# Landmark attention: query scores in four 32-row groups, values weighted straight into the transposed layout, inverses by ln and exp

## The diff under test

- `similar` multiplies 32 rows of channels at a time (two heads) in four row groups, writes four banks of 256 columns each, and uses the same four banks for every tile, so it waits for `centre` of the tile before.
- `attend` no longer has the exponentials as the stationary operand but as the moving one: 8 products with the landmark values and 8 with ones, each into a group of 32 output partitions. The result is already transposed (channels on partitions), and each channel has the sum of its head beside it. `turn_ao` and `take_aoT` fall away.
- The inverse of the sum comes from ScalarE: `Ln`, then `Exp` of its negative (`invert_sums`). `weigh` on VectorE is then one multiplication, and waits for it.
- The orders change: on VectorE `weigh` of tile s-3 stands ahead of `centre` of tile s; on ScalarE `invert_sums` of tile s-2 stands behind `exponent` of tile s; the last functions have a lag of 4 tiles.

```diff
...
-    CHAIN = 57
+    CHAIN = 41
...
@@ -253,12 +253,12 @@
         av_parts = sb("av_parts", [P, CHUNKS, P])
         av_scaled = sb("av_scaled", [P, CHUNKS, GROUP, DH])
         avc = sb("avc", [P, PAIRS, DH])
-        w2 = sb("w2", [P, PAIRS, 2, DH + 1])
+        w2 = sb("w2", [P, PAIRS, 2, DH])
+        head_ones = sb("head_ones", [P, 2, DH])
         mx1 = sb("mx1", [P, 2, HEADS])
         e1T = sb("e1T", [P, 2, PAIRS, P])
-        rd = sb("rd", [P, 2, HEADS])
-        ao = sb("ao", [P, 2, D])
-        aoT = sb("aoT", [P, 2, D])
+        rd = sb("rd", [P, 2, KD, P])
+        aoT = sb("aoT", [P, 2, KD, P])
         ps = ctx.enter_context(nc.psum_tensor("att_ps", [P, 8, 512], F32))
 
         with nc.Block() as block:
@@ -276,11 +276,13 @@
 
             @block.gpsimd
             def _(pool):
-                pool.memset(w2[:], 0.0).then_inc(s["const"], 1)
+                pool.memset(head_ones[:], 0.0).then_inc(s["const"], 1)
                 pool.wait_ge(s["const"], 1)
                 for hh in range(2):
-                    ins = pool.memset(w2[64 * hh:64 * hh + 64, :, hh, DH:DH + 1], 1.0)
-                ins.then_inc(s["batch"], 1)
+                    ins = pool.memset(head_ones[64 * hh:64 * hh + 64, hh, :], 1.0)
+                ins.then_inc(s["const"], 1)
+                pool.wait_ge(s["const"], 2)
+                pool.memset(w2[:], 0.0).then_inc(s["batch"], 1)
 
             @block.vector
             def _(dve):
@@ -479,39 +481,38 @@
 
                     need(dve, s["w2p"], b, 1, 1)
                     for hh, q in halves():
-                        ins = dve.tensor_copy(w2[q, :, hh, 0:DH],
+                        ins = dve.tensor_copy(w2[q, :, hh, :],
                                               ps[q, 0, 0:PAIRS * DH].rearrange("p (r d) -> p r d", d=DH))
                     ins.then_inc(s["w2"], 1)
 
 
                     def centre(t):
-                        base = 2 * (t % 2)
                         need(dve, s["s1"], b, 16, t + 1)
-                        sim = ps[:, base:base + 2, :].rearrange("p c (h j) -> p (c h) j", j=MARKS)
-                        link(dve.tensor_reduce(mx1[:, t % 2, :], sim, X_AXIS, ALU.max))
+                        sim = ps[:, 0:GROUP, 0:KD * P].rearrange("p g (c j) -> p g c j", j=MARKS)
+                        top = mx1[:, t % 2, :].rearrange("p (g c) -> p g c", g=GROUP)
+                        link(dve.tensor_reduce(top, sim, X_AXIS, ALU.max))
                         need(dve, s["t1"], b, 16, t - 1)
-                        dve.tensor_tensor(e1[:, t % 2, :, :], sim, mx1[:, t % 2, :, None].broadcast_to((P, HEADS, MARKS)),
+                        dve.tensor_tensor(e1[:, t % 2, :, :].rearrange("p (g c) j -> p g c j", g=GROUP), sim,
+                                          top[:, :, :, None].broadcast_to((P, GROUP, 2 * KD, MARKS)),
                                           ALU.subtract).then_inc(s["d1"], 1)
 
                     def weigh(t):
-                        need(dve, s["o"], b, 16, t + 1)
-                        o = ps[:, 6, 0:HEADS * (DH + 1)].rearrange("p (h d) -> p h d", d=DH + 1)
-                        link(dve.reciprocal(rd[:, t % 2, :, None], o[:, :, DH:DH + 1]))
-                        need(dve, s["t2"], b, 16, t - 1)
-                        dve.tensor_tensor(ao[:, t % 2, :].rearrange("p (h d) -> p h d", d=DH), o[:, :, 0:DH],
-                                          rd[:, t % 2, :, None].broadcast_to((P, HEADS, DH)), ALU.mult).then_inc(s["ao"], 1)
+                        need(dve, s["rd"], b, 16, t + 1)
+                        need(dve, s["y"], b, 16, t - 1)
+                        dve.tensor_tensor(aoT[:, t % 2, :, :], ps[:, 6, 0:D].rearrange("p (k n) -> p k n", k=KD),
+                                          rd[:, t % 2, :, :], ALU.mult).then_inc(s["aot"], 1)
 
                     def update(t):
                         i = b * BATCH_TILES + t
                         need(dve, s["y"], b, 16, t + 1)
                         need(dve, s["xb"], b, 16, t + 1)
-                        dve.tensor_tensor(sh.x[:, i, :], sh.x[:, i, :], ps[:, 7, 256:512], ALU.add).then_inc(s["xu"], 1)
+                        dve.tensor_tensor(sh.x[:, i, :], sh.x[:, i, :], ps[:, 7, 0:D], ALU.add).then_inc(s["xu"], 1)
                         need(dve, s["xu"], b, 16, t + 1)
                         ins = dve.bn_stats(sh.stats[:, i, :], sh.x[:, i, :])
                         if t == BATCH_TILES - 1:
                             ins.then_inc(s["batch"], 1)
 
-                    steps_of([(0, centre), (3, update), (2, weigh)])
+                    steps_of([(3, weigh), (0, centre), (4, update)])
                     assert links[0] == CHAIN, links[0]
 
             @block.scalar
@@ -609,12 +610,15 @@
                             act.copy(e1T[:, t % 2, 4 * k:4 * k + 4, :],
                                      ps[:, 4 + k, :].rearrange("p (r j) -> p r j", r=4)).then_inc(s["e1t"], 1)
 
-                    def take_aoT(t):
-                        need(act, s["t2"], b, 16, t + 1)
-                        need(act, s["y"], b, 16, t - 1)
-                        act.copy(aoT[:, t % 2, :], ps[:, 7, 0:D]).then_inc(s["aot"], 1)
-
-                    steps_of([(3, take_aoT), (1, take_e1T), (0, exponent)])
+                    def invert_sums(t):
+                        need(act, s["o"], b, 16, t + 1)
+                        need(act, s["aot"], b, 16, t - 1)
+                        of = rd[:, t % 2, :, :]
+                        act.activation(of, ps[:, 6, D:2 * D].rearrange("p (k n) -> p k n", k=KD), ACT.Ln).then_inc(s["ln"], 1)
+                        need(act, s["ln"], b, 16, t + 1)
+                        act.activation(of, of, ACT.Exp, scale=-1.0).then_inc(s["rd"], 1)
+
+                    steps_of([(1, take_e1T), (0, exponent), (2, invert_sums)])
 
             @block.tensor
             def _(pe):
@@ -773,17 +777,17 @@
 
 
                     def similar(t):
-                        need(pe, s["d1"], b, 16, t - 1)
+                        need(pe, s["d1"], b, 16, t)
                         for k in range(KD):
-                            for g, q in halves():
-                                ins = pe.matmul(ps[:, 2 * (t % 2) + g, k * 256:(k + 1) * 256], qT[q, k, t * P:(t + 1) * P],
-                                                klm[q, k, 4 * g:4 * g + 4, :].rearrange("p h j -> p (h j)"),
-                                                start=True, stop=True)
+                            for g in range(GROUP):
+                                q = slice(2 * DH * g, 2 * DH * (g + 1))
+                                ins = pe.matmul(ps[:, g, k * P:(k + 1) * P], qT[q, k, t * P:(t + 1) * P],
+                                                pair_of(klm, GROUP * k + g)[q, :], start=True, stop=True)
                         ins.then_inc(s["s1"], 1)
 
                     def lying_at(p):
 
-                        return 4 * (p % 4 // 2) + 2 * (p // 4) + p % 2
+                        return KD * (p % GROUP) + p // GROUP
 
                     def turn_e1(t):
                         need(pe, s["e1"], b, 16, t + 1)
@@ -796,27 +800,26 @@
 
                     def attend(t):
                         need(pe, s["e1t"], b, 32, 2 * t + 2)
-                        need(pe, s["ao"], b, 16, t)
-                        for p in range(PAIRS):
-                            ins = pe.matmul(ps[:, 6, p * 2 * (DH + 1):(p + 1) * 2 * (DH + 1)], e1T[:, t % 2, p, :],
-                                            w2[:, p, :, :].rearrange("p h d -> p (h d)"), start=True, stop=True)
+                        need(pe, s["aot"], b, 16, t)
+                        for w in range(2):
+                            for k in range(KD):
+                                to = slice((w * KD + k) * P, (w * KD + k + 1) * P)
+                                for j in range(4):
+                                    q, p = slice(32 * j, 32 * j + 32), 4 * k + j
+                                    lhsT = head_ones[:, :, :] if w else w2[:, p, :, :]
+                                    ins = pe.matmul(ps[q, 6, to], lhsT.rearrange("p h d -> p (h d)"), e1T[:, t % 2, p, :],
+                                                    start=True, stop=True)
                         ins.then_inc(s["o"], 1)
 
-                    def turn_ao(t):
-                        need(pe, s["ao"], b, 16, t + 1)
+                    def output(t):
+                        need(pe, s["aot"], b, 16, t + 1)
                         need(pe, s["xu"], b, 16, t)
                         for k in range(KD):
-                            ins = pe.transpose(ps[:, 7, k * P:(k + 1) * P], ao[:, t % 2, k * P:(k + 1) * P], sh.ident[:])
-                        ins.then_inc(s["t2"], 1)
-
-                    def output(t):
-                        need(pe, s["aot"], b, 16, t + 1)
-                        for k in range(KD):
-                            ins = pe.matmul(ps[:, 7, 256:512], aoT[:, t % 2, k * P:(k + 1) * P], wout[:, k, :],
```

(7 more changed lines are left out.)

## The computation

```python
sim1 = jnp.einsum('bhid,bhjd->bhij', q, k_l)      # 2048 rows x 64 landmarks, each head
attn1 = jax.nn.softmax(sim1, axis=-1)
out = attn1 @ (attn2_inv @ (attn3 @ v))
out = out.transpose(0, 2, 1, 3).reshape(b, n, d)
out = out @ Wout + bout
```

## Where the time went without the edit

| what | us |
|---|---|
| median of three executions (3541.27 to 3550.31) | 3542.62 |
| the profiled execution, its time | 3532.64 |
| the profiled execution, its span | 3530.9 |
| tile loop of the first batch, first scores to the last statistics | 215.7 to 308.2 |
| same, stretch 230 to 288: TensorE busy (granted clock 1.00) | 58.00 of 58.00 |
| same, stretch 230 to 288: VectorE busy | 46.07 |
| same, stretch 230 to 288: ScalarE busy | 29.67 |
| `attend` (L801), busy over all 64 tiles, 1024 matmul passes | 126.3 |
| `similar` (L779), busy over all 64 tiles, 512 passes | 81.5 |
| `output` (L815), busy over all 64 tiles, 256 passes | 74.0 |
| `turn_e1` (L792), busy over all 64 tiles, 512 passes | 70.2 |
| `turn_ao` (L809), busy over all 64 tiles, 128 passes | 29.0 |
| `take_aoT` (L615), a copy of 128x256 on ScalarE, mean | 0.373 |
| `take_e1T` (L609), two copies of 128x512 of one tile | 1.07 |

### Profiler output for the unedited kernel

One profiled execution on the slowest core, in us unless ns is written; L12 is line 12 of the kernel. 1 busy time (PEld: TensorE's weight loads), 2 busy tenths in 40 slices (PEclk: granted clock), 3 DMA queues, 4 the chain that ended last, 5 costly groups with the idle time before them and its releaser, 6 DMA issues. The chain is left out here.

```text
span 3530.9 us, 52837 instructions
## 1 busy us (share of the span) xinstructions
PE 2891.7 (82%) x17132; PEld 2003.7 (57%) x17133; DVE 1836.7 (52%) x3244; ACT 1015.2 (29%) x2250; POOL 966.3 (27%) x1048
## 2 busy tenths in 40 slices
PE   5898898888885788888885767775469999999994
PEld 2676676676674455555553433773436666666662
DVE  5454455455466899999984644337512222222222
ACT  2343333343342222222221333661112222222220
POOL 1001001001001344444440322224177072000885
PEclk9888988998997899999996988557779999999997
DMA  3000000000001500000000000004333132111333
GB/s 112 2 1 1 2 1 1 2 1 1 2 1 25 226 0 0 0 0 0 0 0 15 36 30 30 1 0 136 123 115 128 51 93 68 46 46 51 104 107 103
DMA packets 89590, 146.81 MB, mean 42 GB/s; under 512 B 12824, under 2 KB 67736, under 8 KB 89240
## 3 DMA queue, kind: packets, MB, share of 16 engines
q1 hardware_dynamic: 75400, 104.66, 8.8%
q0 software_dynamic: 14016, 39.86, 3.4%
HBM read 71.08 MB, written 73.40 MB: 41 GB/s over the span
## 5 line engine op out<-in xcount | busy, mean ns | idle before, releaser
L2140 PE MATMUL moe_ps<-moe_w,moe_xT 128*128 x1216 | 549.8, 595 | 1.7 <-ACT moe_xT L2168 1.7
L2188 DVE TENSOR_TENSOR moe_y<-moe_sg,moe_ps 128x512 f32<-128x512 f32 x152 | 104.5, 688 | 705.2 <-PE moe_ps L2140 669.9
L2140 PEld LDWEIGHTS moe_ps<-moe_w,moe_xT 128*128 128x128 f32 x1216 | 231.9, 191 | 230.0 <-issue 222.3
L1076 PE MATMUL ffn_ps_gu<-ffn_w_gu_T,ffn_xqT 128*128 128x352 f32 x1024 | 323.9, 470 | 2.9 <-DVE ffn_h L1044 2.4
L2157 PE MATMUL moe_ps<-moe_w,moe_yT 128*128 x1216 | 287.5, 379 | 0.0
L331 POOL TENSOR_TENSOR x<-x,att_bo 128x256 f32 x64 | 46.2, 758 | 793.2 <-DVE att_xn L350 793.2
L1076 PEld LDWEIGHTS ffn_ps_gu<-ffn_w_gu_T,ffn_xqT 128*128 128x128 f32 x1024 | 191.4, 192 | 121.8 <-issue 24.4
L2032 POOL DMA_INDIRECT moe_ya<-rows_out,moe_pos x128 | 125.1, 978 | 469.1 <-issue 341.4
L2157 PEld LDWEIGHTS moe_ps<-moe_w,moe_yT 128*128 128x128 f32 x1216 | 219.3, 190 | 23.6
L1019 POOL TENSOR_TENSOR ffn_ah<-ffn_ah,ffn_mh 128x704 f32<-128x704 f32 x64 | 107.3, 1676 | 399.7 <-DVE ffn_ah L836 399.7
L1095 PE MATMUL ffn_ps_y<-ffn_w_d_T,ffn_hqT 128*128 128x256 f32 (+1 forms) x768 | 211.8, 422 | 5.2 <-ACT ffn_hqT L1001 3.8
(11 more groups left out here) (347 smaller groups left out, 5732.6 us busy)
## 6 DMA issues: line engine op xcount, KB each, us to landing
rows_in<-ffn_zeros SPq DMA_DIRECT2D x38, 512.0 KB, 5.1
moe_xi<-rows_in SPq DMA_DIRECT2D x152, 128.0 KB, 2.0
rows_out<-moe_yo SPq DMA_DIRECT2D x152, 128.0 KB
x<-in_hidden SPq DMA_DIRECT2D x8, 1024.0 KB, 12.0
gate_scratch<-ssm_gate SPq DMA_DIRECT2D x16, 512.0 KB, 2.6
ssm_gin<-gate_scratch SPq DMA_DIRECT2D x16, 512.0 KB, 4.0
moe_w<-in_w1T SPq DMA_DIRECT2D x2, 4096.0 KB, 19.3
out<-x POOLq DMA_DIRECT2D x12, 512.0 KB, 3.7
```

What stands on the lines that cost most here:

```text
L1076: ins = pe.matmul(ps_gu[:, n, 0:FF_HALF], xqT[:, slot, k * P:(k + 1) * P], w_gu_T[:, k, n * FF_HALF:(n + 1) * FF_HALF], start=(k == 0), st ...
L2140: ins = pe.matmul(ps[:, 1 + 2 * slot + half, :], xT4[:, slot, k * P:(k + 1) * P], w1[:, k, bass.ds(expert * (2 * INTER) + half * INTER, IN ...
L2188: dve.tensor_tensor(y[:, slot, :], sg[:, slot, :], ps[:, 2 + 2 * slot, :], ALU.mult).then_inc(s["y"], 1)
```

## Timing with the edit

The kernel now needs 3.6% more time.

| kernel | median us | ratio to the kernel before, 95% interval |
|---|---|---|
| before, four executions | 3541.94 | |
| changed, four executions | 3670.07 (3666.53 to 3674.83) | 1.0365 [1.034, 1.039] |

A forecast was written before the change was run, and what follows sets the result against it. Before, TensorE bounds the tile loop; after, a ring through VectorE and ScalarE with two table loads, about 7.8 us a tile. Four batches at 127 against 92.5 us add 138, the low clock some 15: 3695 us, range 3640 to 3765.

The forecast's parts named there:

- `Ln` and `Exp` would evict each other's table: ScalarE, tile loop: two function table loads a tile, 1.283 us each, 2.6 us plus 0.3 of gaps.
- The ring: VectorE and ScalarE, tile loop: inverse, multiplication, maximum, subtraction, exponential wait in turn; 4.9 us, with table loads about 7.8.
- gaps around the loads: ScalarE, tile loop: 0.3 us a tile beside the 2.6 us of two table loads.
- the hand-overs: Between VectorE and ScalarE, tile loop: waits from engine to engine, counted within 4.9 us before table loads.
- the low clock: TensorE, tile loop: idle half of the time, may get the low clock, near 8 us a tile, some 15 us more.
- fourteen steps of 7.8: Tile loop of a batch: fourteen steps of about 7.8 us, part of 127 us a batch against 92.5.
- start and end: Loop of a batch: 6 us of start and 11 of end, part of the 127 us.
- the 32 passes with 32 stationary columns: TensorE, products of `attend`: about 1.1 us a tile instead of 2.0.
- The scores in four row groups: TensorE, `similar`: saves perhaps 0.4 us a tile.
- 3.7 us of TensorE a tile: TensorE, tile loop: needs about 3.7 us a tile after the change, against 4.87 before.
- The way to the other side: ScalarE: one table serves `Ln` and `Exp`, start and end get shorter; about 3525 us; faster had chance 0.04.

## Review

### Why the time came out as forecast, and where the steps were off

The main cause of the 128 us is that every tile switches ScalarE's function table twice, 1.283 us each, at a place where VectorE waits for it. With the joint set of ln and exp named once, and nothing else changed, the kernel took 3502.6 us instead of 3670.1, less than the kernel before (3544.2 on the same chip). The loads cost this much only because of the order of the work: with them left in and maximum and subtraction put ahead of the multiplication, it took 3558.7 us.

- That `Ln` and `Exp` would evict each other's table in every tile held: 64 loads for each of the two. The price of one was read from the old trace (1283 ns) and was the same to the nanosecond.
- That the order of the work closes a ring through the inverse, the multiplication, the maximum, the subtraction and the exponential held: with the loads left in and only VectorE's order changed, the time fell from 3670.1 to 3558.7 us. A reader who had added up ScalarE's list alone would have found 5.34 us a tile; one who had only followed the waits without the loads would have found 4.66. The 7.36 us come from the two together.
- The ring was sized at 7.8 us and measured 7.36. The forecast had added 0.3 us of gaps around the loads and some for the hand-overs. The trace has next to none: 261.08 + 1.283 = 262.36, and `Ln` starts at 262.37; the maximum starts 0.35 us after the start of a multiplication that lasts 0.43 us.
- That TensorE, idle half of the time, would fall to the low clock and add some 15 us was wrong. It was idle a third of the time (busy for 52.37 of the 79 us from 230 to 309), and the mean granted clock there was 0.81 of 2.4 GHz; in the kernel before it had been 1.00 from 230 to 288 us. With the loads left in and only VectorE's order changed, TensorE was idle a third of the time as well (31.61 of 48 us busy), and the granted clock was 1.00; what made it fall in the changed kernel stays open. Where the clock was at the low level, 1.2 GHz, the eight transposes took 1.97 us instead of 1.10. But the turn with 1.97 us (multiplication at 257.15 to 264.51) and the next with 1.10 us (264.51 to 271.87) both last 7.36 us. TensorE lies outside the ring and has slack, and the slack took it. The twelve full turns of each of the four batches last 7.36 or 7.37 us, and the four whole loops 123.5 to 124.6 us. The two groups of transposes are shown at the end of this section.
- The time fell 25 us below the forecast of 3695, and in part by errors that offset each other. A whole loop, from its first scores, had been put at 127 us (its terms, fourteen steps of 7.8 and 17 for start and end, add up to 126.2) and measured 335.50 - 212.01 = 123.5, which is 14 us in four batches. Fourteen steps of 7.36 are 6.2 us less than forecast, and start and end took 20.5 us, 3.5 more: 25 us too much and 14 too little in four batches, and 3 us of rounding up. The 15 us for the clock were not spent. About 4 us of the 128 lie outside the loops; the executions of the kernel before alone lie 18 us apart.
- The work taken from TensorE was sized well: the 32 passes with 32 stationary columns were put at 1.1 us, and their two halves start at 265.09 and 265.52 and end at 266.17. The scores in four row groups had been expected to save 0.4 us, and their sixteen passes took 0.73 us where the eight before had taken 1.14. But the forecast's 3.7 us of TensorE a tile do not follow from its savings, which leave 4.87 - 0.45 - 0.9 - 0.4 = 3.1. With maximum and subtraction first and the granted clock at 1.00, TensorE was busy for 3.5 us a tile (31.61 of 48 us, 5.34 us a tile). At most the term for the clock hung on that. The work saved earned nothing in the changed kernel, since TensorE no longer set the pace.
- The way to the other side (one table serves both, put at about 3525 us) was cheaper still when it was made: 3502.6 us. That forecast left the tile at the time it had before and gave about 17 us for a shorter start and end. The loop of a batch, from its first scores, takes 301.97 - 218.73 = 83.2 us there against 92.5, 37 us in four batches of the 42 by which the medians differ. Most of the 9.3 us lies at the end: from the last maximum to the last statistics the kernel before needs 308.20 - 287.64 = 20.6 us, the one with the joint table 301.97 - 288.85 = 13.1, which is 7.4 us less. The first scores give 0.8, and twelve turns of 4.66 instead of 4.88 us give 2.6, of which the first three steps take back 1.6. In the last steps of the kernel before, TensorE waits for the inverse and the copy of the transposed output, and the mean granted clock was 0.72 from 288 to 309 us; with the joint table it was 1.00 from 288 to 302. By the durations of the rows (sixteen products 3.47 instead of 1.87 us, two output projections 2.07 and 2.08 instead of 1.03, and of 1.10 with the joint table, two transposes 0.69 instead of 0.44) the low clock makes up about 3.9 of the 7.4 us, an estimate.

The start and the end of the loop with the joint table, and the granted clock at its end (window: its length, busy us of TensorE, its weight loads, VectorE, ScalarE, GpSimd, then granted clock, DMA share, GB/s):

```profile
218.73 1.24 PE L785 MATMUL att_ps<-att_klm,att_qT 32*128 32x128 f32 x16 [0.68 <-DVE att_w L484]
...
288.85 1.22 DVE L493 TENSOR_REDUCE att_mx<-att_ps 128x16 f32<-128x1024 f32 x1
...
301.54 0.43 DVE L511 BATCH_NORM_STATS2 stats<-x  x1
```

```profile
288.00:302.00 14.00, 10.06 (x132) 7.33 (x131) 8.01 (x16) 5.94 (x13) 0.00 (x0) 1.00 0.01 4
```

The end of the loop in the kernel before, TensorE:

```profile
299.68 3.47 PE L801 MATMUL att_ps<-att_w,att_e1T 128*128 128x34 f32 x16
...
305.10 2.08 PE L815 MATMUL att_ps<-att_wout,att_aoT 128*128 128x256 f32 x4 [0.46 <-ACT att_aoT L615]
```

The transposes of two successive turns of the changed kernel, TensorE, from the timeline:

```profile
261.11 1.97 PE L796 MATMUL att_ps<-ident,att_e 128*128 128x128 f32 x8
...
268.47 1.10 PE L796 MATMUL att_ps<-ident,att_e 128*128 128x128 f32 x8 [0.36 <-ACT att_e L604]
```

The windows view over the two, in the same order:

```profile
261.10:263.10 2.00, 1.99 (x9) 1.99 (x10) 0.00 (x0) 1.97 (x3) 0.00 (x0) 0.50 0.00 0
268.40:269.60 1.20, 1.13 (x9) 1.13 (x10) 0.00 (x0) 1.18 (x2) 0.00 (x0) 1.00 0.00 0
```

The granted clock was 0.50 under the first, the low level, and 1.00 under the second, and both turns lasted 7.36 us.

### What to carry to other kernels

When ScalarE gets a second transcendental function, look for table loads inside the loop before anything else, and name the set that serves both ahead of it; here one line was worth 167 us. Before changing the order of an engine's list, follow one value around all engines until it comes back to the same place, and add up what lies on the way: here the tile took the longest of such rings and of the engines' own lists (7.36 us by the ring, 5.34 by ScalarE's full list once the ring was open), and the work moved off TensorE earned nothing while the ring set the pace. After one ring is opened, look for the next; here it ran through a PSUM bank that has no double.

### What the runs showed of the hardware that was not expected

- A switch of tables costs hardly more than the load itself. In the changed kernel `Ln` ends at 262.37 + 0.38 = 262.75, the load starts at 262.77, ends at 264.05, and `Exp` starts at 264.07: 1.32 us from function to function. The Trainium skill (page "ScalarE: Activation LUTs", section "What ACT_TABLE_LOAD costs") states about 1283 ns for the load, which agrees (1283 ns), and 1380 ns of draining beside it, 2.66 us in all. For these back-to-back activations the trace differs, and it decides: at 2.66 us a switch the ring would have been about 10 us long and the kernel some 170 us slower than it was, by an estimate from that page's figure and the 128 loads.
- The compiled program did not choose the joint set by itself, although `Ln` and `Exp` of one value stand side by side: 128 loads. By the same page (section "Table sets: the hidden batching unit") ln then exp is one load. Here that holds only where the set was named by hand, ahead of the loop.
